# Value products of the second cross layer: groups of eight slots in place of four

### Which function is being tuned?

```python
def _L1_xattn_ref(query, key, value, attn_mask, Wq, Wk, Wv, Wo):
    q = _heads(query @ Wq.T)
    k = _heads(key @ Wk.T)
    v = _heads(value @ Wv.T)
    logits = jnp.einsum('bhqd,bhkd->bhqk', q, k) * SCALE
    masked = jnp.where(mask, logits, -1000000000.0)
    weights = jax.nn.softmax(masked, axis=-1)
    weights = weights * mask.astype(weights.dtype)
    denom = jnp.maximum(weights.sum(axis=-1, keepdims=True), 1e-09)
    weights = weights / denom
    out = jnp.einsum('bhqk,bhkd->bqhd', weights, v)
    ...
    return out @ Wo.T
...
x = x + jnp.tanh(g_xattn[1]) * _L1_xattn_ref(_layernorm(x, axis=-1), ctx_1024, ctx_1024, mask_SxS2_bk0, ...)
```

### What does the change do?

In the masked layer a value group takes eight slots, and there are sixteen `probs` buffers. The first cross layer keeps four and eight. `pv_mm` counts value groups over both layers, so a function gives the count that belongs to a sequence and a group.

```diff
-        probs = [sb(f"probs{r}", [P, 4 * S]) for r in range(8)]
+        GROUP = 8 if masked else 4
+        VALUES = SLOTS // GROUP
+        probs = [sb(f"probs{r}", [P, 4 * S]) for r in range(2 * GROUP)]
...
-        GROUP = 4
-        VALUES = SLOTS // GROUP
+        def products_until(n, w):
+
+            return SLOTS // 4 * min(n, lo) + VALUES * (n - lo) + w if n >= lo else SLOTS // 4 * n + w
...
-                            act.wait_ge(xs.pv_mm, (n - 2) * VALUES)
+                            act.wait_ge(xs.pv_mm, products_until(n - 2, 0))
...
-                    after(act, xs.pv_mm, (n * SLOTS + i) // GROUP - 1)
+                    after(act, xs.pv_mm, products_until(n, i // GROUP - 1))
...
-                    act.wait_ge(xs.pv_mm, (n + 1) * VALUES)
+                    act.wait_ge(xs.pv_mm, products_until(n + 1, 0))
```

### Where does the old version spend its time?

One profiled execution on the slowest core, in us unless ns is written; L12 is line 12 of the kernel. 1 busy time (PEld: TensorE's weight loads), 2 busy tenths in 40 slices (PEclk: granted clock), 3 DMA queues, 4 the chain that ended last, 5 costly groups with the idle time before them and its releaser, 6 DMA issues. The chain is left out here.

```text
span 669.7 us, 14659 instructions; the slowest of 8 cores (656.7 to 669.7 us)
## 1 busy us (share of the span) xinstructions
PE 612.2 (91%) x5189; PEld 386.2 (58%) x5189; DVE 455.6 (68%) x1348; ACT 390.0 (58%) x1002; POOL 186.3 (28%) x261
## 2 busy tenths in 40 slices
PE   4789999999997899999957999999999978998996
PEld 2635565655553666666632456656655546668785
DVE  3598888888852688888878877787888524362412
ACT  2606676677775477777730466766666634674531
POOL 6312405023060476767720050060000009000000
PEclk9977999999999799999965699999999985697999
DMA  4799272493725000000001115406300016000000
GB/s 135 158 205 166 61 166 77 122 245 83 195 68 134 1 2 2 1 2 2 1 2 44 29 54 135 86 19 165 76 2 1 2 46 207 1 1 1 1 1 12
DMA packets 30777, 45.47 MB, mean 68 GB/s; under 512 B 10590, under 2 KB 17638, under 8 KB 30704
## 3 DMA queue, kind: packets, MB, share of 16 engines
q1 hardware_dynamic: 29752, 44.21, 27.5%
q10 hardware_dynamic: 952, 0.32, 0.2%
HBM read 34.12 MB, written 10.00 MB: 66 GB/s over the span
## 5 line engine op out<-in xcount | busy, mean ns | idle before, releaser
L1046 ACT ACTIVATE x_probs<-x_act_ps 128x400 f32<-128x400 f32 (+1 forms) x384 | 179.0, 505 | 72.4 <-PE x_act_ps L892 68.2
L863 PE MATMUL x_dve_ps<-x_k_st,x_q_st 96*100 96x512 bf16 (+1 forms) x384 | 152.8, 409 | 11.2 <-DVE x_o_ps L1100 5.1
L1111 DVE CUSTOM_DVE_ANT_0 x_piece_masked<-x_dve_ps,x_mask_q 100x512 bf16<-100x512 f32 (+1 forms) x192 | 117.7, 656 | 27.1 <-PE x_dve_ps L863 24.6
L892 PE MATMUL x_act_ps<-x_q_st,x_k_st 102*128 102x200 bf16 (+1 forms) x768 | 129.4, 252 | 1.9 <-ACT x_probs L1046 1.2
L1114 DVE TENSOR_REDUCE x_max_parts<-x_dve_ps 100x1 f32<-100x512 f32 (+1 forms) x192 | 114.8, 651 | 19.2 <-PE x_dve_ps L863 17.0
L892 PEld LDWEIGHTS x_act_ps<-x_q_st,x_k_st 102*128 102x128 bf16 (+1 forms) x768 | 69.4, 99 | 62.2 <-ACT x_probs L1046 10.9
L906 PE MATMUL x_o_ps<-x_probs,x_v 128*18 128x200 f32 x1536 | 84.0, 336 | 2.2 <-ACT x_probs L1046 1.9
L863 PEld LDWEIGHTS x_dve_ps<-x_k_st,x_q_st 96*100 96x100 bf16 x384 | 49.5, 129 | 37.4 <-DVE x_max_parts L1114 14.1
L888 PE MATMUL x_act_ps<-x_mask_k,ident_bf 128*128 128x400 bf16 x192 | 65.1, 339 | 0.5 <-ACT x_q_st L1037 0.5
L906 PEld LDWEIGHTS x_o_ps<-x_probs,x_v 128*18 128x18 f32 x1536 | 35.6, 97 | 35.6 <-ACT x_probs L1046 21.6
L1603 ACT ACTIVATE cell_probs<-cell_s_ps,cell_neg_top 100x100 f32<-100x100 f32 x192 | 50.7, 354 | 0.2 <-DVE cell_neg_top L1656 0.2
(11 more groups left out here) (259 smaller groups left out, 1010.4 us busy)
## 6 DMA issues: line engine op xcount, KB each, us to landing
x_k_st<-x_k_dram SPq DMA_DIRECT2D x42, 361.0 KB, 7.3
x_k_dram<-x_k_parts SPq DMA_DIRECT2D x24, 361.0 KB, 5.5
x_ctx_raw<-in_ctx SPq DMA_DIRECT2D x8, 704.0 KB
x_k_st<-x_k_dram SPq DMA_DIRECT2D x12, 180.5 KB, 4.8
moe_w<-in_L_ffn_w SPq DMA_DIRECT2D x1, 2048.0 KB, 9.5
x_q_st<-x_q_dram SPq DMA_DIRECT2D x36, 50.0 KB, 2.2
x_q_dram<-x_q_par SPq DMA_DIRECT2D x6, 150.0 KB, 2.1
cell_Wq<-in_L_ffn_Wq SPq DMA_DIRECT2D x1, 384.0 KB
```

Source lines behind the costliest of these rows:

```text
L863: nc.tensor.matmul(dve_bank(("max", n, i))[0:S, 0:w], q_st[r][0:SPLIT, h // 2, (h % 2) * S:(h % 2) * S + S], k_st[r][0:SPLIT, h // 2, c0:c ...
L892: mm = nc.tensor.matmul(out[:, t * 2 * S:(t + 1) * 2 * S], k_st[r][0:FOLD, pair0 + t, ch * P:ch * P + k], q_st[r][0:FOLD, pair0 + t, :], s ...
L1046: nc.scalar.activation(probs[i % (2 * GROUP)][0:k, :], act_bank(("exp", n, i))[0:k, 0:4 * S], ACT.Exp, scale=SCALE).then_inc(xs.exp_out, 1)
L1111: nc.vector.tensor_tensor_reduce(piece_masked[:, i % 2, 0:w], piece, mask_q[:, c0:c0 + w], 1.0, LEAST, ALU.add, ALU.max, max_parts[:, h, j ...
```

### What were the times without the change?

| what | before |
|---|---|
| device time, median of 3 runs | 670.56 us (666.12 to 670.66) |
| span of the profiled execution, slowest core | 669.7 us |
| TensorE matmul busy | 612.2 us (91%) |
| VectorE busy | 455.6 us (68%) |
| ScalarE busy | 390.0 us (58%) |
| stretch 495 to 515 us: TensorE, VectorE, ScalarE busy | 20.00, 16.79, 13.79 of 20 us, granted clock 1.00 |
| exponential (L1046), mean over both layers | 505 ns, x384 |
| value matmul (L906), mean over both layers | 336 ns, x1536 |

### What was expected?

TensorE was taken to bound the second cross layer; -4.6 us for removed bursts, +0.6 slots without maxima, +0.3 last burst, +1.2 weight-load wait gave -2.5 us, about 668. Forecast 667.5 us given the spread of earlier times, range 663 to 671.5.

### What happened to the run time?

Faster: a run takes 1.1% less time than it did.

| | before | after |
|---|---|---|
| device time, median | 671.25 us | 661.92 us (lowest 660.03) |
| ratio | | 0.9891, 95% interval 0.9861 to 0.9922 |
| span of the profiled execution, slowest core | 669.7 us | 660.0 us |
| TensorE, VectorE, ScalarE busy | 612.2, 455.6, 390.0 us | 600.7, 454.1, 388.8 us |

The account below looks back on a forecast made before the run.

Parts of the forecast that it names:

- TensorE sets the pace in this stage: Second cross layer: TensorE at full clock bounds it, VectorE next (16.79 of 20 us busy), ScalarE behind.
- 0.23 us lost around each burst of value products: Regular cadence: each burst loses 0.13 us after its matmuls and 0.10 us ahead, waiting for exponentials and the switch.
- about 20 removed bursts bring 4.6 us: Bursts halve from 48 to 24; about 20 lie where maxima are computed, 20 x 0.23 = 4.6 us saved.
- the slots without maxima get slower: Last 30 slots, ScalarE nearly binding: eight slots take 5.0 us, 0.15 worse, four times, 0.6 us lost.
- the exponential: Slots without maxima: six exponentials at 0.49 us each were counted within the 5.0 us for eight slots.
- the last long burst costs 0.3 us: End of the second cross layer: the last burst lies exposed and adds 0.3 us.
- TensorE waits longer for VectorE: Eight TensorE slots in a row with only four banks: the weight load's 12.8 us wait grows by 1.2 us.
- The way to 672 us: Banks run out in long stretches, 5.6 us of VectorE idle not recovered, ScalarE's restart costs the rest: slower by 0.2%.
- The sum for the stage, 2.5 us: Second cross layer: -4.6 + 0.6 + 0.3 + 1.2 = -2.5 us.
- from the saving of the stage to the device time: Whole kernel: the 2.5 us saved was carried to about 668 us, with 667.5 us predicted given the earlier times' spread.

### Why was the prediction right in its direction and too small in its size?

The main cause of the measured gain is not the work that the groups of eight save. It is TensorE's granted clock in the experts' part, the second layer's part behind the cross attention, which the change does not touch. When the cross layer ends, the clock drops to half (granted clock 0.50, the level of 1.2 GHz), and before the change it came back to 2.4 GHz only 26 to 36 us after the last copy of the value sums, which ends the cross layer, on three of eight cores (a tail, from this copy to the end, of 120.8 to 126.1 us), and 16 to 18 us after it on the others (116.0 to 117.6). The device time is that of the slowest core. The shorter stage moved the copy against the fall, and no core of the profiled execution came back later than 22.1 us; the largest tail went from 126.1 to 117.6 us. Over all executions that count the mean time went from 671.0 to 663.7 us, 7.3 less, of which the saved work is 2.4. In twenty further executions of the kernel before, run beside the experiments, 74 of 160 cores had a mean clock of 0.929 or less, the mark of a late return in the profiles, at least one in every execution; of the changed kernel it was 10 of 152 cores, in seven of 19 executions, and these took 667.1 to 669.6 us against 660.0 to 662.4 of the others. The proof is that more work does the same: with five repeated matmuls (1.07 us) added to the kernel before, it took 664.75 us against 672.08, and none of its cores was late. And in the changed kernel, with twelve repeated matmuls (2.56 us) the kernel took 676.46 us, the four times from 668.88 to 676.78, where 2.56 us of work alone would have given 664.5; with thirteen it took 671.0, the ten times from 665.32 to 673.55. With eleven the executions on record took 664.77, 664.97 and 676.43 us and two far more, too few to say what the twelfth matmul cost.

Why so little work matters is shown too: the clock's fall doesn't follow the end of the work. In the kernel before it came 167.25 us after the clock's last rise, in the layer's first sequence, on all eight cores, and the copy came 163.4 to 165.0 us after that rise. After the change the fall came again after 167.25 us on six cores, with the copy at 162.2 to 162.6; on the other two it came at one earlier place, as with five repeats added to the kernel before it came at one later place on seven cores.

Point by point:

- That TensorE sets the pace in this stage, with 0.23 us lost around each burst of value products: right. Eight slots, which had two bursts and now have one, went from 6.24 to 5.99 us.
- That about 20 removed bursts bring 4.6 us: too much. The three later sequences of the layer gave 0.49, 1.08 and 0.67 us, 2.24 together. The first gave about 0.2 us: from its first maximum's matmul to its copy it took 69.7 and is 69.5 us, on cores with the clock's return at the same place in it. The second sequence, where the next keys are prepared in between, kept 0.49 of the 1.4 us that its six removed bursts should give. TensorE now stands idle there for 0.58 us (busy 45.83 of 46.41) where it was 0.16 (46.74 of 46.90); the rest of the shortfall is not explained by a run.
- That the slots without maxima get slower, 0.15 us for each eight: wrong in sign. They took 4.69 us in place of 4.86. The term that was mis-sized is the exponential: I took 0.49 us each, near the 505 ns that one lasts in the mean. Back to back they come every 0.41 us (eight in 3.28), so ScalarE still had 1.41 us of idle in eight slots. The trace of the kernel before had it already, four in 1.69 us with 0.74 us idle ahead of them:

```profile
531.98 1.69 ACT L1046 ACTIVATE x_probs<-x_act_ps 128x400 f32<-128x400 f32 x4 [0.74 <-PE x_act_ps L892]
```

- That the last long burst costs 0.3 us: wrong. With that burst alone split in two, the last sequence took 32.82 us against 32.70 in the changed kernel.
- That TensorE waits longer for VectorE: the weight load's wait for the maxima went from 12.8 to 14.2 us, close to the 1.2 us allowed, though a wait of the weight load isn't wholly time of the stage. The way to 672 us, where the four banks run out and VectorE can't catch up, shows nowhere: the regular eight slots took 5.99 us.
- The sum for the stage, 2.5 us, is what was measured (2.24 and about 0.2), by luck: the errors of its terms cancelled. The failed step is the one after it: from the saving of the stage to the device time. I put nothing for all that lies behind the stage, without a reason, and forecast 667.5 us, with a low end of 663 us. There the largest tail lost 8.5 us. The median was 661.92; the ratio, taken on the 670.56 us of before, gives 663.3.
- That the buffers don't matter was not argued but is so in the time: sixteen of them with groups of four gave 671.7 us. Nor does the shape of the last bursts: with the last group split the kernel took 660.81 us.

Where the fall must land for a late return of the clock stays open. Falls at 2.2 to 2.4 us after the copy had it before the change; with thirteen repeats falls at 5.2 us had it, where 5.0 and 5.1 had a return at 22.1 us and 5.6 to 5.7 one at 15.9; two falls at 2.42 and 2.44 us in one execution, with twelve repeats, led to returns at 26.3 and 40.0 us. So the place is very sharp, or it is not the only thing that counts.

Behind the last copy TensorE thins out, to 9.33 us busy of 15 on the slowest core before, and the granted clock of that stretch was 0.57. This is as the Trainium skill has it ("TensorE: Matmul & The Clock Gate", part 1, on the clock gate): the throttled state is the default, and activity releases it. The way back is not so simple here: on that core TensorE was busy for 4.95 to 5.00 of each 5 us from 15 to 35 us after the copy and stayed at 0.50. The same page of the Trainium skill says that the cost of getting back varies from run to run with the phase of the gate at the kernel's start; here the tails varied from 116.0 to 126.1 us between the cores of one execution. It puts that cost under 1% of a typical kernel. Here the spread is 10 us in 670, 1.5%, and before the change it was in the time of every execution, as the slowest core counts; the measurement decides.

### What carries over to other kernels?

Before a gain of a few us is put down to the code, compare the stages of several cores between fixed marks, and the granted clock behind the stage: if an untouched part changed by more than the touched one, its clock is the first suspect. On eight cores the slowest counts, so a mishap that met 74 of 160 cores was in all twenty times. A control that only adds work (here 1 us) tells a true saving from a shifted phase, and a kernel tuned by such differences alone may be tuned to chance. Look at the single times too: where they lie in two groups, as 660.0 to 662.4 and 667.1 to 669.6 us here, a median of a few of them tells little.

### What did the runs show that was not expected?

- One place of the program has several lengths at the same work: the experts' part took 115.9 to 117.6 us where the clock came back within 22.1 us of the stage's end, 120.8 or 120.9 where it came back at 26.2 to 26.3, 125.0 at 40.0, and 125.7 to 126.2 at 36.0 to 36.4.
- The clock's fall came 167.25 us after its last rise on all eight cores of the kernel before, though the last copy came up to 1.6 us later after that rise on some cores than on others.
- TensorE's matmul share doesn't tell when the clock comes back: in the kernel before, core 2 was busy for 4.95 to 5.00 of each 5 us from 15 to 35 us after the copy and stayed at 0.50.
- The bursts of value products cost some 0.23 us each beyond what their matmuls add, an estimate from the starts around them: the same at 16 matmuls (0.88 us) as at 32 (1.55 us).
